# Two tables of edge attributes made one with rows of 12, in a four-layer graph network

**Trace summary.** One profiled execution on the slowest core, in us unless ns is written; L12 is line 12 of the kernel. 1 busy time (PEld: TensorE's weight loads), 2 busy tenths in 40 slices (PEclk: granted clock), 3 DMA queues, 4 the chain that ended last, 5 costly groups with the idle time before them and its releaser, 6 DMA issues. The chain is left out here.

```text
span 5421.1 us, 113728 instructions
## 1 busy us (share of the span) xinstructions
PE 4145.5 (76%) x21582; PEld 3128.7 (58%) x21583; DVE 3480.4 (64%) x11197; ACT 1926.8 (36%) x5540; POOL 3877.0 (72%) x3395
## 2 busy tenths in 40 slices
PE   0888888888884466766677888888888688877878
PEld 0666666666662344544455677777777556555656
DVE  4665555665553633333334788888887588888886
ACT  1322222222221222222222444444343455555554
POOL 2688888888885377777775477777777277777774
PEclk9655555555555788788877999999999788888788
DMA  5566666666666255555553466666665133333332
GB/s 158 89 89 93 89 93 92 89 93 88 93 90 129 65 180 179 178 182 180 178 177 118 151 191 192 188 191 191 189 190 174 39 57 57 56 56 56 56 56 59
DMA packets 822279, 660.17 MB, mean 122 GB/s; under 512 B 444329, under 2 KB 711251, under 8 KB 820826
## 3 DMA queue, kind: packets, MB, share of 16 engines
q0 software_dynamic: 214432, 287.62, 26.1%
q1 hardware_dynamic: 607674, 370.53, 25.1%
q10 hardware_dynamic: 96, 1.20, 0.1%
HBM read 464.78 MB, written 225.68 MB: 127 GB/s over the span
## 5 line engine op out<-in xcount | busy, mean ns | idle before, releaser
L670 POOL DMA_INDIRECT G<-table,src_it x2496 | 2515.4, 1008 | 896.9 <-issue 753.6
L642 POOL DMA_INDIRECT sums<-work,idx x832 | 1284.5, 1544 | 320.1 <-issue 180.0
L1388 DVE TENSOR_TENSOR big<-psum,big 128x129 f32 (+2 forms) x2496 | 825.1, 331 | 766.1 <-PE psum L766 533.1
L800 PE MATMUL psum<-work 128*128 128x128 f32 x1664 | 629.4, 481 | 192.5 <-DVE work L1435 163.3
L1037 ACT ACTIVATE work<-psum,work 128x128 f32<-128x128 f32 x832 | 305.8, 368 | 1066.2 <-PE psum L792 1066.2
L800 PEld LDWEIGHTS psum<-work 128*128 128x128 f32 x1664 | 413.0, 308 | 383.8 <-DVE work L1435 380.1
L887 PE MATMUL psum<-big,oh 128*128 128x256 f32 x1664 | 517.6, 466 | 131.8 <-DVE big L1572 91.9
L792 PE MATMUL psum<-big,work 128*128 x1664 | 583.7, 453 | 0.0
L766 PE MATMUL psum<-G,oh 128*128 128x129 f32 x1664 | 320.1, 353 | 336.9 <-DMA G<-table,src_it 320.2
L1427 DVE TENSOR_SCALAR work<-G,src_it 128x128 f32<-128x128 int32 x832 | 271.9, 327 | 388.8 <-PE psum L800 382.4
L766 PEld LDWEIGHTS psum<-G,oh 128*128 128x128 f32 x1664 | 275.1, 250 | 386.6 <-issue 364.7
(11 more groups left out here) (230 smaller groups left out, 6765.1 us busy)
## 6 DMA issues: line engine op xcount, KB each, us to landing
e_pre<-work SPq DMA_DIRECT2D x208, 512.0 KB
work<-e_pre SPq DMA_DIRECT2D x208, 512.0 KB
G<-e_src SPq DMA_DIRECT2D x832, 64.0 KB, 3.1
G<-table,src_it POOLq DMA_INDIRECT x2496
work<-e_a SPq DMA_DIRECT2D x832, 32.0 KB
e_a<-in_edge_attr_dram SPq DMA_DIRECT2D x51, 488.0 KB
sums<-work,idx POOLq DMA_INDIRECT x832
work<-e_a SPq DMA_DIRECT2D x832, 4.0 KB
```

The costliest lines, as they stand in the source:

```text
L642: pool.indirect_dma_start(sums[k % COPIES], bass.IndirectOffsetOnAxis(ap=idx[:, k:k + 1], axis=0), z_out[:, k, :], None, compute_op=ALU.ad ...
L670: pool.indirect_dma_start(G[:, k, 0:wid], None, tab, bass.IndirectOffsetOnAxis(ap=src_it[:, n:n + 1], axis=0)).then_inc(quad_in[k // 4], 16)
L800: t.matmul(bank[4 + s % 2][:, 0:P], same[:, s % 4, :], scaled[:, s % 4, :], start=True, stop=True).then_inc(ph["sum_done"], 1)
L1388: v.tensor_tensor(to, ps, to, ALU.add).then_inc(EDGE[layer]["acc_done"], 1)
```

**Starting point.**

| | before |
|---|---|
| median of three runs | 5422.37 us (5420.13 to 5423.58) |
| profiled execution, own time | 5422.77 us |
| span in the trace | 5421.1 us |
| busy: TensorE / VectorE / ScalarE / GpSimd | 4145.5 / 3480.4 / 1926.8 / 3877.0 us |
| layer 0 scatters (L642), first and last start | 172.2 and 1708.6 us |
| layer 3 loads of attributes (L464), first and last start | 4303.1 and 5340.0 us |

**Task.**

```python
for layer in (L0, L1, L2, L3):           # written out in the reference
    h = relu(layernorm(x)); x = x + layer(h, ...)
# layer 0: segment_sum(h[src] * edge_weight, dst) @ W.T, batch norm, relu
# layer 1: relu(segment_sum(relu(h @ Wm.T + bm)[src], dst) @ Wu.T + bu) + h
# layer 2: messages silu([h[src], h[dst], e64] @ w1 + b1) @ w2 + b2, gated; mean by dst; update
# layer 3:
hid = silu(edge_attr_8 @ (fc_w1 / sqrt(8))) * SILU_NORM
w0, w1, w2, w3 = split(hid @ (fc_w2 / sqrt(64)), 4)       # 32 each
es, ev = edge_attr_4[:, :1], edge_attr_4[:, 1:4]
se, ve = s[src], v[src]
mid = [w0*se*es, w3*dot(ve, ev)/sqrt(3), (w1*se) outer ev, (w2*es)*ve]
out = segment_sum(mid, dst) / 4 @ w_lin2 / 8
```

**Change tried.** The internal tables of 8 and of 4 values an edge become one table with rows of 12, the 8 first. The copies of layer 0 write strips of 8 and of 4 values into its rows. Layer 3 makes one load of 128 rows of 12 an item where it made one of 8 and one of 4; TensorE transposes 48 columns for 32, and fc_w1 stands in rows 12 j to 12 j + 8 with zeros between. The wait for the loads stands ahead of the two matmuls with fc_w1 of the quad before. The path for unsorted edges and the writes to the table's tail follow suit.

```diff
-        e_a4, e_a8, e_a64 = dram("e_a4", [2 * EPAD, 4]), dram("e_a8", [2 * EPAD, 8]), dram("e_a64", [2 * EPAD, 64])
+        e_a12, e_a64 = dram("e_a12", [2 * EPAD, 12]), dram("e_a64", [2 * EPAD, 64])
...
-        fc1q = spare3[0:32, 0:256].rearrange("p (a b) -> p a b", b=P)
+        fc1q = spare3[0:48, 0:256].rearrange("p (a b) -> p a b", b=P)
...
-        a8q, a4q = view(768, [8, 4, 8]), view(1024, [8, 4, 4])
+        a12q = view(768, [8, 4, 12])
...
                 def copy(at, n):
-                    for to, of in ((e_a64, edge_attr_64), (e_a8, edge_attr_8), (e_a4, edge_attr_4)):
-                        even = lambda a: a.rearrange("e k -> (e k)").rearrange("(q c) -> q c", q=16 if n == FIRST else P)
-                        sp.dma_start(even(to[bass.ds(half + at, n), :]),
-                                     even(of[bass.ds(at, n) if not isinstance(at, int) else slice(at, at + n), :])).then_inc(a64_copied, 16)
+                    of = bass.ds(at, n) if not isinstance(at, int) else slice(at, at + n)
+                    even = lambda a: a.rearrange("e k -> (e k)").rearrange("(q c) -> q c", q=16 if n == FIRST else P)
+                    strips = lambda a: a.rearrange("(q c) k -> q c k", q=16)
+                    sp.dma_start(even(e_a64[bass.ds(half + at, n), :]), even(edge_attr_64[of, :])).then_inc(a64_copied, 16)
+                    sp.dma_start(strips(e_a12[bass.ds(half + at, n), 0:8]), strips(edge_attr_8[of, :])).then_inc(a64_copied, 16)
+                    sp.dma_start(strips(e_a12[bass.ds(half + at, n), 8:12]), strips(edge_attr_4[of, :])).then_inc(a64_copied, 16)
...
                     for j in range(4):
                         r = sp.snap(regs[k % 4 * 4 + j], min_val=0, max_val=ROWS - 1)
-                        sp.dma_start(a8q[:, k, j, :], e_a8[bass.ds(r * P, P), :]).then_inc(attr3[k], 16)
-                        sp.dma_start(a4q[:, k, j, :], e_a4[bass.ds(r * P, P), :]).then_inc(attr3[k], 16)
+                        sp.dma_start(a12q[:, k, j, :], e_a12[bass.ds(r * P, P), :]).then_inc(attr3[k], 16)
...
                         pe.wait_ge(ph["ev_done"], q)
+                    if live(0):
+                        pe.wait_ge(attr3[k % 8], landed(64, 8, q, k, 0) + ATTR3_BEFORE)
+                    if live(1):
                         for h in range(2):
-                            mm = t.matmul(bank[1][:, h * P:(h + 1) * P], fc1q[:, h, :], aT3[0:32, (k - 1) % 2, :], start=True, stop=True)
+                            mm = t.matmul(bank[1][:, h * P:(h + 1) * P], fc1q[:, h, :], aT3[0:48, (k - 1) % 2, :], start=True, stop=True)
                         mm.then_inc(ph["h_done"], 1)
                     if live(0):
 
-                        if live(1):
-                            pe.wait_ge(ph["ev_done"], q)
-                        pe.wait_ge(attr3[k % 8], landed(128, 8, q, k, 0) + ATTR3_BEFORE)
-                        t.transpose(bank[0][0:32, 0:P], a8q[:, k % 8, :, :].rearrange("p a f -> p (a f)"), ident[:]).then_inc(ph["t_done"], 1)
+                        t.transpose(bank[0][0:48, 0:P], a12q[:, k % 8, :, :].rearrange("p a f -> p (a f)"), ident[:]).then_inc(ph["t_done"], 1)
```

More of the change, by code:

```diff
@@ L470, in load_fc @@
                 for j in range(4):
-                    sp.dma_start(fc1q[8 * j:8 * j + 8, j % 2, 64 * (j // 2):64 * (j // 2) + 64], fc1).then_inc(fc_in, 16)
+                    sp.dma_start(fc1q[12 * j:12 * j + 8, j % 2, 64 * (j // 2):64 * (j // 2) + 64], fc1).then_inc(fc_in, 16)
                 for h in range(2):
@@ L556, in tails @@
                 for to, of in ((e_src, s_i[0:TN, 0:1]), (e_dst, s_i[0:TN, 1:2]), (e_w, s_f[0:TN, 0:1]),
-                               (e_a4, s_64[0:TN, 0:4]), (e_a8, s_64[0:TN, 0:8]), (e_a64, s_64[0:TN, 0:64])):
+                               (e_a12, s_64[0:TN, 0:12]), (e_a64, s_64[0:TN, 0:64])):
                     pool.dma_start(to[T0:EPAD, :], of).then_inc(tails_in, 16)
@@ L565, in _ @@
                 pool.dma_start(sums[k].rearrange("(p b) d -> p (b d)", p=P), zeros).then_inc(scattered[k], 16)
-            pool.wait_ge(tails_in, 6 * 16)
+            pool.wait_ge(tails_in, 5 * 16)
             pool.wait_ge(plan_ready, 1)
@@ L584, in tile @@
                         for k in range(2):
-                            held(pool, sort_out[k], t * 48)
+                            held(pool, sort_out[k], t * (48 - 16 * k))
                         held(pool, sort_bin, t * 16)
@@ L591, in tile @@
                                    (s_f[0:n, 0:1], edge_weight[sl].rearrange("(e o) -> e o", o=1)),
-                                   (a12[0:n, 0, 0:4], edge_attr_4[sl, :]), (a12[0:n, 1, 0:8], edge_attr_8[sl, :]),
+                                   (a12[0:n, 0, 8:12], edge_attr_4[sl, :]), (a12[0:n, 0, 0:8], edge_attr_8[sl, :]),
                                    (s_64[0:n, :], edge_attr_64[sl, :]))):
@@ L603, in tile @@
                     for q, (to, of) in enumerate(((e_src, s_i[0:n, 0:1]), (e_dst, s_i[0:n, 1:2]), (e_w, s_f[0:n, 0:1]),
-                                                  (e_a4, a12[0:n, 0, 0:4]), (e_a8, a12[0:n, 1, 0:8]), (e_a64, s_64[0:n, :]))):
+                                                  (e_a12, a12[0:n, 0, :]), (e_a64, s_64[0:n, :]))):
                         pool.indirect_dma_start(to, at, of, None).then_inc(sort_out[q // 3], 16)
@@ L611, in _ @@
                 for k in range(2):
-                    pool.wait_ge(sort_out[k], (full + 1) * 48)
+                    pool.wait_ge(sort_out[k], (full + 1) * (48 - 16 * k))
             pool.nop()
@@ L1074, in body @@
                             act.wait_ge(ph["h_done"], q - 1)
-                        a.activation(aT3[0:32, k % 2, :], bank[0][0:32, 0:P], ACT.Copy).then_inc(ph["ev_done"], 1)
+                        a.activation(aT3[0:48, k % 2, :], bank[0][0:48, 0:P], ACT.Copy).then_inc(ph["ev_done"], 1)
                     if live(1):
@@ L1087, in body @@
                             last = a.activation(msg3[:, o % 4, j, P:P + 64], pr3[:, o % 2, j, 1, 0:2, :].rearrange("p t f -> p (t f)"),
-                                                ACT.Copy, scale=a4q[:, o % 8, j, 1:2])
+                                                ACT.Copy, scale=a12q[:, o % 8, j, 9:10])
                         last.then_inc(ph["es_done"], 1)
@@ L1091, in body @@
                             last = a.activation(msg3[:, o % 4, j, 0:P], pr3[:, o % 2, j, 0, :, :].rearrange("p t f -> p (t f)"),
-                                                ACT.Copy, scale=a4q[:, o % 8, j, 0:1])
+                                                ACT.Copy, scale=a12q[:, o % 8, j, 8:9])
                         last.then_inc(ph["es_done"], 1)
@@ L1533, in body @@
                     g4 = G[:, o % 4 * 4:o % 4 * 4 + 4, :]
-                    ev = a4q[:, o % 8, :, 2:4].unsqueeze(3).broadcast_to([P, 4, 2, MUL])
+                    ev = a12q[:, o % 8, :, 10:12].unsqueeze(3).broadcast_to([P, 4, 2, MUL])
                     to = msg3[:, o % 4, :, P:L3W].rearrange("p j (t f) -> p j t f", t=4)
```

**Estimate beforehand.** It took GpSimd's gathers to pace layer 3 and layer 0's scatters to go on unchanged. From 5422 us it subtracted 4 us for layer 3 and added nothing for layer 0: 5418 us, range 5404 to 5470.

**Outcome.** New time over old: 1.0139, so slower.

| | before | changed |
|---|---|---|
| median (6 runs each) | 5422.72 us | 5497.72 us |
| lowest to highest | 5420.13 to 5425.35 us | 5487.87 to 5506.52 us |
| profiled execution, own time | 5422.77 us | 5505.57 us |
| span in the trace | 5421.1 us | 5503.9 us |
| layer 0 scatters, first to last start | 172.2 to 1708.6 us | 171.4 to 1789.6 us |

The changed kernel is slower: ratio 1.0139, 95% interval 1.0126 to 1.0152, 75 us.

The account below looks back on a forecast made before the run.

Parts of the forecast that it names:

- Which engine sets the pace: Layers 0 and 3: the change acts where neither the engine it relieves nor the one it loads paces; GpSimd paces layer 3.
- Layer 3 is worth a few microseconds: Layer 3: halving SyncE's loads wins at most GpSimd's 8.2 us of waits for VectorE; half taken, 4 us.
- The price of a small piece at the DMA engines: Layer 0 copies: each 16- or 32-byte piece costs 8 ns, so 2 us of the engines in each 16 items.
- The scatters go on as before: Layer 0: the engines take the new pieces within the 29.5 us of 16 items, so scatters lose nothing.
- The strongest way to the other side: Layer 0: small DRAM writes cost 80 ns, adding 8 us x 51, about 5830 us; slower by over 0.2% had chance 0.32.

**Why the prediction was wrong.**

It forecast 5418 us, four less than before, and got 75 us more. The main cause is the small copies of layer 0: 3904 writes of 32 and 16 bytes into the rows of 48 bytes of the new DRAM table, issued in one burst every 16 items. Without them the kernel took 5414.26 us, 5 us less than the kernel before on the same chip (5419.49); with them alone put into the kernel before it took 5507.14 us beside 5426.39 on another chip, 81 us more.

**Which engine sets the pace: right.** In layer 0 GpSimd's scatters come one in 1.85 us, each waits for the scatter four before, and nearly all that the change cost appeared between them: 81.8 us more from the first scatter to the last, at an unchanged 1540 ns for each.

**Layer 3 is worth a few microseconds: right as a bound.** It was put at 4 us, since the gathers set the pace there and waited only 8.2 us in 900. GpSimd's waits for VectorE in the first 900 us of the layer fell from 8.2 to 0.9 us, but from the first to the last gather the layer took 1066.9 us before and 1065.9 after, 1.0 us less; on one chip it took 1070.0 with the two loads an item and 1066.5 with one. The times of the runs do not resolve so little.

**The price of a small piece at the DMA engines: nearly right.** 8 ns were put in, taken from small loads of layer 3; the trace has the pieces at 10 ns each.

**"The scatters go on as before": this step failed.** The prediction weighed the pieces against idle time of the DMA engines, found room, and put the delay of the scatters at nothing. It took the busy time of the engines as the whole price. The price showed behind the pieces: in the 4 us after the last one of a burst the engines started a median of 297 packets of 512 bytes where they had started 771 after the old copies, and behind one burst GpSimd waited 1.14 and 2.03 us for its next scatters where it had before waited at most 0.3 us. 82 us over 51 bursts are 1.6 us a burst. The mean share of the engines does not show it: from 400 to 1600 us they were busy 62.3% of the time before the change and 68.6% after.

Four runs on one chip, the one on which the kernel lost 45 us and not 81, tell what it is. Measured from the first to the last scatter, the small copies in one burst into DRAM cost 43.9 us over the run without them. The same pieces read in the same burst but written into SBUF cost 10.9 us: most of the loss is the writing into DRAM. The same pieces into DRAM, but in eight parts spread over the 16 items, cost 10.1 us: most of it needs the burst. SyncE, which issues the copies, is not the cause: the copy that it takes longest to issue held it as long with the pieces into SBUF (a median of 2620 ns) as in the changed kernel (2614). Why parts cost less was not measured. An estimate that would fit: four scatters in flight at 1.85 us each leave one about 7.4 us from start to completion, and a short delay may pass within that.

The Trainium skill, DMA: Bandwidth & Descriptors, section Specifications, says that below 512 bytes a DMA engine reads, modifies and writes. That line makes no difference between DRAM and SBUF, where the runs show a large one for the same pieces (43.9 us against 10.9); no run here shows the reading itself, nor where the writes are held up.

**The strongest way to the other side** named the right place and direction, but with a price of 80 ns a piece at the engines, and so about 400 us. The traces show 10 ns and slow traffic behind the burst; the measured loss of 75 us lies between nothing and 400 us, and the range, with its end at 5470, left it out.

What stays open: why the same kernel lost 81 us on one chip and 45 us on another, and whether small pieces side by side in DRAM would cost as much as these, which lie in rows 48 bytes apart; neither was tried. Nor do the runs tell where the last 10 us of the scatters go, which stay with the pieces in SBUF and with the eight parts alike.

**What to carry to other kernels.**

A layout that saves loads in one stage is paid for where the table is written: here copies with pieces of 16 and 32 bytes into DRAM cost little engine time and still held up the scatters that GpSimd waits for. Look at the waits for completions beside the copy, and at the packets moved just behind it, not at the mean share of the engines. If such a copy must be made beside a pacing stream, spread it out: with the small copies in eight parts between the scatters of 16 items the changed kernel took 5428.74 us, on the chip where the kernel before with the same copies in one burst took 5464.58.

**What the runs showed of the hardware.**

- Behind a burst of 3904 small DRAM writes the other packets slowed down: a median of 297 packets of 512 bytes in 4 us where 771 went before. Behind one of the worst bursts 40 scatter packets went in 4 us where 386 had gone, and a packet of the hardware queue took 356 ns where it had taken 31. With the same pieces into SBUF the median was 736.
- The small pieces themselves were short, some 10 ns each, into DRAM and into SBUF.
- SyncE was held at the second of the two small copies of each 16 items: a median of 2614 ns to issue where the copies before the change took 531. Into SBUF the hold was the same (2620 ns), with little loss of time; in eight parts it was gone (527 ns).
- The same kernel's loss differed by chip: 45 us of 5419.49 on one, 81 us of 5426.39 on another, while the kernels before differed by 7 us.
